# GpSimd's indirect gathers given other places in the schedule of a mixture-of-experts and attention kernel

## The edit

In the first expert layer six tiles instead of twelve are fetched ahead, and the first half's fetches run on until load 16. The second half's rows begin at load 18 instead of 16. One root is taken one load later. In attention the fetches wait for other counts, and the root that stood between them now follows them; one of VectorE's combining steps is moved by two steps of attention. In the second expert layer the second half's rows begin at load 21 instead of 16 and are spread to load 42, and the first half's results are fetched one per load from load 26, so that 12 of the 32 are left for after the last load. A triple such as `(18, NL + 3, 3, 2, 2)` stands for loads 18 to NL + 2, with the counts 3, 2, 2 picked by the load's number modulo 3; NL is 23.

```diff
--- before.py
+++ after.py
@@ -1325,19 +1325,18 @@
                 pool.memset(V1[q][:, :, :, HD:HD + 1], 1.0).then_inc(s_vzero, 1)
             pool.wait_ge(s_vzero, 14)
             root_gpsimd(pool, 0, 0)
-            outs = expert_gpsimd(pool, 0, 12, spread((0, 14, 2)),
-                                 spread((16, NL + 3, 2), (NL + 6, NL + 14, 1), (NL + 14, NL + 20, 2)),
+            outs = expert_gpsimd(pool, 0, 6, spread((0, 17, 2)),
+                                 spread((18, NL + 3, 3, 2, 2), (NL + 5, NL + 14, 1), (NL + 14, NL + 20, 2)),
                                  spread((NL + 3, NL + 5, 3), (NL + 5, NL + 6, 2), (NL + 6, NL + 14, 1),
                                         (NL + 20, 2 * NL, 2)),
-                                 ((-1, 1, 1), (NL + 9, 2, 0, tiles_of_chunks(0)), (2 * NL - 1, 3, 0, tiles_of_chunks(1))))
+                                 ((-1, 1, 1), (NL + 10, 2, 0, tiles_of_chunks(0)), (2 * NL - 1, 3, 0, tiles_of_chunks(1))))
             for n in range(KT // 2 + 6, KT):
-                wait(pool, s_max, 2 * (n - KT // 2) + 4)
+                wait(pool, s_max, 2 * PAIRS + 2 * max(n - 3 * KT // 4, 0))
                 next(outs)
-                if n == 3 * KT // 4 + 3:
-                    root_gpsimd(pool, 4, 0, tiles_of_chunks(2))
+            root_gpsimd(pool, 4, 0, tiles_of_chunks(2))
             outs = gathers_out(pool, 1)
             for n in range(KT):
-                wait(pool, s_exp2, (4, 72)[n // (KT // 2)] + 2 * (n % (KT // 2)))
+                wait(pool, s_exp2, (18, 72)[n // (KT // 2)] + 2 * (n % (KT // 2)))
                 if n == 10:
                     root_gpsimd(pool, 5, 0, tiles_of_chunks(3))
                 next(outs)
@@ -1346,8 +1345,8 @@
                     root_gpsimd(pool, 6 + n // (KT // 2), 1, tiles_of_chunks(c, c + 1))
             root_gpsimd(pool, 8, 0)
             outs = expert_gpsimd(pool, 2, 6, spread((0, 17, 2)),
-                                 spread((16, NL + 3, 3, 3, 2), (NL + 3, 2 * NL, 1)),
-                                 spread((NL + 3, NL + 15, 1, 1, 2), (NL + 15, 2 * NL, 2)), ((4, 9, 1),))
+                                 spread((21, NL, 3), (NL, NL + 20, 2, 1, 2)),
+                                 spread((NL + 3, 2 * NL, 1)), ((5, 9, 1),))
             for _ in outs:
                 pass
             for _ in gathers_out(pool, 3):
@@ -1442,7 +1441,7 @@
             side, made = chained(route_norm(dve, 8, 0, 1), route_vector(dve, 2, 0)), rows_vector(dve)
             attention_vector(dve, (finish(dve, 4, 0, 2), lambda i: 2 * int(2 <= i <= 4), 5),
                              (finish(dve, 5, 0, 3), spans((8, 9, 1), (12, 13, 1), (20, 20, 2)), 2 * PAIRS + 5),
-                             (finish(dve, 6, 1, 0, 1), spans((16, 17, 1), (24, 25, 1), (32, 33, 1), (36, 36, 2)),
+                             (finish(dve, 6, 1, 0, 1), spans((18, 19, 1), (26, 27, 1), (32, 33, 1), (36, 36, 2)),
                               4 * PAIRS + 5),
                              (finish(dve, 7, 1, 2, 3), spans((48, 49, 1), (56, 57, 1), (64, 65, 1), (68, 68, 2)),
                               8 * PAIRS + 5),
```

## What the kernel has to compute

```python
x = x + 0.5 * ffn(layernorm(x))      # mixture of experts, top 2 of 8
x = x + attention(layernorm(x))      # 16 sequences of 256, 16 heads of 8, full softmax
x = x + 0.5 * ffn(layernorm(x))      # same expert weights again

def ffn(x):                          # 4096 tokens of 128, float32
    scores = softmax(x @ gate_w.T)
    _, sel = top_k(scores + expert_bias, 2)
    order = argsort(sel.reshape(-1), stable=True)      # tokens sorted by expert
    routed = x[order // 2] * top_scores[order][:, None]
    for e in range(8):               # hidden width 352
        h = silu(xe @ w1[e]) * (xe @ w3[e])
        out = out + h @ w2[e] * m
    return zeros.at[order // 2].add(routed_out)
```

## Baseline

| what | value |
|---|---|
| median of 3 runs | 820.38 us (817.2 to 821.34) |
| the profiled execution's own time | 821.97 us |
| its span | 820.2 us |
| mean granted clock of TensorE | 0.908 |
| TensorE matmul busy | 646.0 us (79%) |
| VectorE busy | 447.0 us (55%) |
| ScalarE busy | 387.2 us (47%) |
| GpSimd busy | 303.5 us (37%), 313 instructions |
| chain that ended last | PE 51%, DVE 17%, issue 8%, DMA 6%, another core or an unknown queue 6%, POOL 5%, ACT 5% |

### Its profile

How to read it: one execution, slowest core, us unless ns; L and a number is a source line. 1 busy time by engine, 2 the same in 40 slices (tenths; PEclk the granted TensorE clock), 3 DMA queues, 4 the chain that set the end, 5 groups by cost and what they waited for, 6 DMA issues and landing times.

```text
span 820.2 us, 14896 instructions
## 1 busy us (share of the span) xinstructions
PE 646.0 (79%) x5038; PEld 487.6 (59%) x5038; DVE 447.0 (55%) x1163; ACT 387.2 (47%) x910; POOL 303.5 (37%) x313
## 2 busy tenths in 40 slices
PE   6576998998988757997899998886999946999400
PEld 6465897988765323544454554454889935889400
DVE  5844732233455947887989998872476301233211
ACT  0632663444323536666777787772546611344100
POOL 6075514464422353014200010004554075565474
PEclk9997999999999758899999999998999976999855
DMA  6254877776981523234443442034669744887422
GB/s 236 104 178 127 250 221 196 196 226 170 282 230 40 181 62 111 92 113 149 126 121 93 139 136 92 3 108 137 194 181 273 207 114 109 226 221 230 134 78 61
DMA packets 98906, 126.02 MB, mean 154 GB/s; under 512 B 12496, under 2 KB 76496, under 8 KB 98576
## 3 DMA queue, kind: packets, MB, share of 16 engines
q1 hardware_dynamic: 86864, 100.15, 40.5%
q0 software_dynamic: 9088, 18.63, 9.4%
q10 hardware_dynamic: 2880, 6.30, 2.0%
HBM read 89.37 MB, written 35.39 MB: 152 GB/s over the span
## 4 chain that ended last, share of the span: by engine, by line
PE 51%; DVE 17%; issue 8%; DMA 6%; another core or an unknown queue 6%; POOL 5%; ACT 5%; SPq 2%; POOLq 0%; ACTq 0%; DVEq 0%
PE banks L685 11%; PE banks L657 8%; PE banks L666 7%; PE banks L673 7%; DVE mx L817 7%; PE banks L1069 5%; POOL rows L589 4%; PE banks L1042 2%; PE banks L473 2%; PE banks L953 2%; PE banks L647 2%; ACT PT L1083 2%; DMA WR<-in_experts 2%; DMA xe<-routed_rows,idx 1%
## 5 line engine op out<-in xcount | busy, mean ns | idle before, releaser
L569 POOL DMA_INDIRECT xe<-routed_rows,idx x156 | 150.0, 962 | 271.9 <-PE banks L647 127.2
L817 DVE TENSOR_REDUCE mx<-banks 128x2 f32<-128x512 f32 x256 | 163.9, 685 | 23.7 <-PE banks L1044 13.4
L1083 ACT ACTIVATE PT<-banks 128x512 f32<-128x512 f32 x256 | 141.1, 605 | 52.8 <-PE banks L1055 37.6
L738 DVE TENSOR_TENSOR hidT<-banks,act 96x256 f32<-96x256 f32 (+1 forms) x92 | 34.9, 380 | 228.4 <-ACT act L719 146.9
L589 POOL DMA_INDIRECT rows<-slots_out,slot x128 | 123.3, 964 | 93.6 <-issue 29.2
L685 PE MATMUL banks<-WR,hidT 128*128 128x128 f32 x936 | 123.1, 280 | 3.4 <-ACT ye L728 3.4
L657 PE MATMUL banks<-xeT,WR 128*128 128x256 f32 (+1 forms) x368 | 90.3, 369 | 37.3 <-issue 34.0
L685 PEld LDWEIGHTS banks<-WR,hidT 128*128 128x128 f32 x936 | 115.1, 196 | 6.4 <-issue 4.9
L657 PEld LDWEIGHTS banks<-xeT,WR 128*128 128x128 f32 x368 | 60.7, 197 | 45.5 <-issue 37.3
L666 PE MATMUL banks<-xeT,WR 128*96 128x256 f32 (+1 forms) x368 | 85.9, 358 | 0.0
L673 PE MATMUL banks<-xeT,WR 128*128 128x256 f32 (+1 forms) x368 | 84.6, 353 | 0.0
(11 more groups left out here) (160 smaller groups left out, 897.4 us busy)
## 6 DMA issues: line engine op xcount, KB each, us to landing
WR<-in_experts SPq DMA_DIRECT2D x92, 544.0 KB
stacks<-split SPq DMA_DIRECT2D x32, 384.0 KB
slots_out<-ye SPq DMA_DIRECT2D x156, 64.0 KB
QS<-stacks SPq DMA_DIRECT2D x64, 112.0 KB
KS<-stacks SPq DMA_DIRECT2D x64, 112.0 KB
routed_rows<-xn ACTq DMA_DIRECT2D x16, 256.0 KB, 5.1
routed_rows<-xn SPq DMA_DIRECT2D x12, 256.0 KB, 2.1
xe<-routed_rows,idx POOLq DMA_INDIRECT x156
```

Source lines behind the costliest of these rows:

```text
L569: eng.indirect_dma_start(xe[:, i % XR, a, :], None, routed_rows[h], bass.IndirectOffsetOnAxis(ap=idx[h][:, tile:tile + 1], axis=0))\
L817: eng.tensor_reduce(mx[:, :, e, pair], maxima_bank(f)[:, :].rearrange("p (q n) -> p q n", q=2), AX.X, ALU.max).then_inc(s_max, 1)
L1083: eng.activation(PT[:, u % 4, 1 - k].rearrange("p t n -> p (t n)"), PS[f % 3], ACT.Exp, scale=scale).then_inc(s_exp2, 1)
```

## Forecast, written ahead of the run

TensorE was taken to pace both expert layers, and TensorE with VectorE attention, with holes made by runs of GpSimd fetches. The sum was 820.4 - 30 (holes) + 6.4 (tail) = 797 us, range 779 to 818 us.

## Timing with the edit

The kernel now needs 4.1% less time.

The changed kernel takes 786.03 us (median of 10 runs, 783.44 to 789.73), the kernel before 820.30 us (median of 10). The ratio is 0.9588, with a 95% interval of 0.9558 to 0.9618, so the change saves 34 us. The forecast was 797 us, with a range of 779 to 818 us.

The account below looks back on a forecast made before the run.

Parts of the forecast that it names:

- every engine stands still: Where the change acts, holes in which all engines idle while GpSimd fetches without a pause, held up by those fetches.
- four holes: Second expert layer, first twelve-tile lead, next half's first rows and attention: together 34.9 us, about 30 expected back.
- 14.3 us were counted: Second expert layer: TensorE idles 14.3 us amid 24 fetches 1.25 us apart, starting at 654.87 us.
- 7.1 us were counted: Attention: pieces of 3.4 and 3.7 us in the chain of waits, behind ten fetches around one root.
- 3.4 us were counted: Next half's first rows: a hole of 3.4 us in the chain of waits.
- 10.1 us counted: First twelve-tile lead: a hole of 10.1 us in the chain of waits.
- The tail: After the last load: thirteen fetches from 762.55 us make the last 32 start 6.4 us later, all on the end.
- a way to be wrong: Rival: frequent fetches from load 26 make holes too, so they only move: 827 us; chance of over 0.5% slower 0.12.
- 30 - 6.4: Whole kernel: about 30 us gained from the holes, less 6.4 us lost in the tail, from 820.4 to 797 us.

## Afterwards

### Why the time fell, and where the prediction was off

**The main cause.** Long unbroken series of GpSimd's indirect fetches held TensorE up, and with it every engine that waited for TensorE, and the change breaks them up. In the kernel before, 24 of them stood 1.25 us apart in the second expert layer, and three loads there took 33.7 us instead of 13.1. A kernel that added 12 fetches that nothing reads to the changed one lost 11.9 us where they stood in a row and 2.3 us where they came three per load. A kernel that kept the 24 but set a memset of GpSimd ahead of each had no such hole (a stretch in which nearly all but GpSimd stands idle) in its place, and one of 24 us came back where the delayed fetches piled up into a series of 30. The traces also show what it is not: GpSimd was 89% busy between the memsets and the loads took 11.1 us, and in the hole of the kernel before the DMA engines were 28% busy, with 57 GB/s, against 76% and 221 GB/s ahead of it.

**What bounds the kernel: right, but put too widely.** The prediction took the holes, in which TensorE waits for nothing that the profile names, to be made by series of fetches, not by lack of work or of data. The runs bear that out. It also said that every engine stands still in them. What is late is what TensorE hands over, by 7 to 22 us in the largest hole. VectorE started 0.04 us after ScalarE had handed over, in the same hole.

**The size of the gain: too small.** It added up 34.9 us of idle time in four holes and expected 30 of them back. By load 26 of the second layer the changed kernel was 51.2 us ahead. The step that failed is the price of the holes:

- In the second layer 14.3 us were counted, the idle time of one instruction, and 20.6 us came back between loads 23 and 26. ScalarE's waits around that idle time were long too (up to 8.8 us), and TensorE's clock had fallen: in the 14 us in which it did almost nothing the granted clock was 0.60 of 2.4 GHz on average, so mostly the lower level of 1.2 GHz, and a group of four matmuls behind them took 2.05 us instead of 1.03.
- In attention 7.1 us were counted and 15.3 came back. The prediction took two waits of the chain, 3.4 and 3.7 us. The same chain has three more of their kind close by (2.9, 2.2 and 3.6 us), and the five make 15.8 us. Attention's part alone, without the rest of the change, brought 11.1 us, and the stretch in which 11 fetches had stood in a row fell from 29.7 to 19.9 us.
- For the next half's first rows in the first layer 3.4 us were counted and 5 came back. No run tried this part alone.
- The start was near, 10.1 us counted and 9 gained. With twelve tiles instead of six fetched ahead again the changed kernel took 796.91 us, 10.9 more.

**The tail: right.** The prediction had the last 32 fetches start 6.4 us later because 12 others now stand in front of them. It is 6.9 us. The stores of the last loads used to be what they waited for, and now it is GpSimd itself.

**The loss over loads 27 to 45: missed in the sum.** The prediction named it only as a way to be wrong, that up to three fetches per load keep GpSimd nearly as busy as an unbroken series. It was part of the outcome: these loads take 75.5 us instead of 64.0. With all results of that layer's first half fetched and added behind the loads, these took 62.9 us. So in place of 30 - 6.4 stands 51.2 - 11.5 - 6.9, which is the 32.8 us between the two spans. The two misses partly cancel, by luck, and the forecast of 797 us was 11 us too high.

**What stays open.** Why TensorE is late in such a series is not known. The Trainium skill, page "SBUF — State Buffer", section "SBUF: two separate sides", says that engines and DMA use separate ports of the memory and that only VectorE and GpSimd share a pair. The trace agrees as far as it goes: instructions of VectorE and ScalarE inside the hole took their usual time (an activation 0.60 us). What grew was the time between the end of TensorE's matmuls, as the trace has it, and the instruction that waited for them. No run tried whether fetches that aren't indirect do the same.

### What to carry to other kernels

Look at GpSimd's timeline for long series of DMA issues with no pause, and at the other engines' waits there for ones that end on nothing known. Add up all such waits, not only the longest. Give such a series places in the schedule, a few per step of the pacing engine, and don't let a late producer, or another instruction of GpSimd that stands before them in program order and waits, save them up, because the backlog is then issued in one go. Weigh what is pushed past the last load: it costs its full 1.25 us per fetch there, and three per load cost something too.

### What the runs showed of the hardware

The loss grows with the length of the series. The start of ScalarE's copy of a turned load marks the place in the schedule, and in attention the start of its copy of a sequence's turned tile. The loss is the time between two marks around the series, less that between the same marks in the trace of a kernel without it. In the rows of 14 and 24 that is the changed kernel, which still has 8 in a row there, and in the row of 8 it has 5.

| fetches in a row | between | time lost there, us |
|---|---|---|
| 12 added, three per load, at most six in a row | loads 17 and 21 | 2.3 |
| 8 (before, from 128.72 us) | loads 18 and 20 | 3.5 |
| 11 (before, from 283.70 us) | fourth and fifth sequence mark in attention | 9.8, against attention's part alone |
| 12 (added, unread) | loads 17 and 21 | 11.9 |
| 14 (before, from 49.49 us; put back alone) | loads 1 and 4 | 9.9; 10.2 |
| 24 (before, from 654.87 us) | loads 23 and 26 | 20.6 |
| 30 (behind the memsets, from 703.87 us) | loads 35 and 37 | 32.8, against the kernel before |

For each fetch that a series has over what stands there in the kernel it is compared with, about 1 us or more is lost. The 12 fetches in pieces of three to six cost 0.2 us each. The series itself is not slowed: its fetches stay 1.25 us apart while TensorE and those that wait for it stand. A spacing of 2.1 us, with GpSimd 89% busy, left no hole: the same three loads took 11.1 us, against 13.1 in the changed kernel.

In the hole of the kernel before TensorE's matmuls were handed over up to 22 us after the trace has them ended, while ScalarE's results were handed over within 0.1 us.
